# Convolution stage: operands turned round, rows stored to DRAM, and the power product's halves summed on VectorE

## The chip, the cores and the metric

The kernel runs on one core of a Trainium2 chip. The metric is the device time of one execution in microseconds (us), lower is better.

## What is computed

Sixteen sequences of 384 rows, each row 512 wide. 256 rows of a sequence are convolution kernels of a diagonal state-space model, 128 come from a small network on text positions. All go through two layers (a chunked state-space mixer, a ternary feed-forward, a linear attention, a mixture of experts). Cut to what matters here:

```python
# image rows: C is [16, 256, 64] complex, K is [16, 256, 512]
dt = exp(log_dt); dtA = A * dt
Ct = B * C / (1 - dtA / 2) * dt
dA = (1 + dtA / 2) / (1 - dtA / 2)
K = 2 * einsum('chn,hnl->chl', Ct, exp(log(dA) * l)).real
# text rows
h = relu(relu(pos * w1 + b1) @ w2 + b2) @ w3 + b3
h = concatenate([K, h], axis=1)
# the state-space mixer works on the normalised rows, its result is added to h
h = h + ssd(layernorm(h))
```

The power of dA at position l = 128 l1 + l0 is a product of two parts: V holds dA to the power l0 (128 positions), W holds Ct times dA to the power 128 l1 (4 values by 16 sequences). Real and imaginary parts of the 64 modes lie on 128 partitions, so that one product over partitions gives the real part.

## The kernel before

The kernel is a chain of stages with a barrier between them: convolution (tok_phase), state-space mixer (ssd_phase), feed-forward, attention, routing and experts. Only the first two are touched, and what is kept between them.

**tok_phase.** SyncE loads parameters, text inputs and C (L172 to L176). VectorE works out dA, its squares and the power tables (L228 to L300), with hT as scratch memory. Then a loop runs over 32 groups of eight channels, with two buffers. VectorE's step (L309 to L315) makes Wa and Wb, the two halves of W, sums them into Wa, and makes V1 and V2, the two halves of V, which it does not sum. TensorE's step (L209, L210) runs, for each channel, two products into the same place: V1 times W and V2 times W, with V as the stationary operand (128 columns) and W as the moving one (64 columns). ScalarE (L187) copies the 128x512 result into hT in SBUF, in another order of the axes, which keeps all 16 x 256 image rows transposed. A group's factors wait for the products of two groups earlier (K_ready), the products for the copy (K_copied). The text states (TextStates, L97 to L133) are made at the start and stay in SBUF as h2T; the last product with w3 is not made there.

**ssd_phase.** 48 tiles of 128 rows, three to a sequence: two of image rows, one of text rows. Each engine has its own program, a step per tile; within a step s.live(2) marks work for the tile two ahead, s.live(1) for the next, s.live(-1) for the one before. run_tiles peels six steps, then loops over six steps at a time. The queues, in the order of their instructions:

- SyncE: loads hT or text columns of a tile three ahead (L406, L409), stores a result (L417).
- TensorE: makes rows of tile t+2 from hT by four transposes, or the text rows by a product with w3 (h_rows, L688, L690), into the PSUM bank T0; four products L744; transposes of xn for t+1 (L699) and of Y for t-1 (L753); L760, the state update's product, which waits for xw_ready from GpSimd; then the output product L771 in four parts, the projections L718 and L719, and 64 small mixing products L780, interleaved.
- ScalarE: copies T0 into h (L488), four exponentials (L533), further copies, softplus and decays.
- VectorE: statistics of h for t+2 (L565 to L571); four mixing-matrix products (L619), each after an exponential; xn for t+2 (L579); state updates (L600, L606) and sums.
- GpSimd: for t+2 the power -0.5 (L439) and h plus bias (L442), then for tile t x_dt_decay (L468, sets xw_ready), then for t+1 D times x (L449), the wide product L453 and x times dt (L457).

h has two buffers, h_plus_bias six.

Of the kernel before, what the change touches and what calls it, by code (L numbers as in the profile page):

```python
# [15 lines left out]
P = 128  # L16
# [77 lines left out]
class TextStates:  # L94
# [3 lines left out]
    def __init__(self, nc, mem, ctx, h2T, w1, b1, w2, b2, pos):  # L98
        sem = lambda name: mem.sem("txt_" + name)
        sb = lambda name, shape, dt=F32: ctx.enter_context(nc.sbuf_tensor("txt_" + name, shape, dt))  # L100
        self.h2T, self.sources, self.n = h2T, (w1, b1, w2, b2, pos), B * TXT
        self.p, self.h1 = sb("pos", [P, self.n], I32), sb("h1T", [P, self.n])
        self.cols = sb("cols", [P, 2])
        self.b2c, self.w2 = sb("b2", [64, 1]), sb("w2", [P, 64])
        self.ps = ctx.enter_context(nc.psum_tensor("txt_ps", [64, self.n], F32))
        self.loaded, self.h1_ready, self.h2_ready, self.ones_set = (
            sem("loaded"), sem("h1_ready"), sem("h2_ready"), sem("ones_set"))

    def sync(self, sp):
        w1, b1, w2, b2, pos = self.sources  # L110
# [4 lines left out]
        sp.dma_start(self.w2[:, :], w2).then_inc(self.loaded, 16)  # L115

    def gpsimd(self, pool):
        pool.memset(self.h2T[64:65, :], 1.0).then_inc(self.ones_set, 1)
        pool.wait_ge(self.ones_set, 1)

    def scalar(self, act):
        act.wait_ge(self.loaded, 80)
        act.activation(self.h1[:, :], self.p[:, :], ACT.Relu, bias=self.cols[:, 1:2], scale=self.cols[:, 0:1])\
           .then_inc(self.h1_ready, 1)
        act.wait_ge(self.h2_ready, 1)
        act.activation(self.h2T[0:64, :], self.ps[:, :], ACT.Relu, bias=self.b2c[:, :])

    def tensor(self, pe):
# [4 lines left out]
        last.then_inc(self.h2_ready, 1)  # L133


def tok_phase(nc, mem, hT, c_ri, c_ir, log_dt, inv_a_real, a_imag, b_re, b_im, sign, text):
# [5 lines left out]
    with ExitStack() as ctx:  # L142
# [8 lines left out]
        flat = [hT[:, 2 * i:2 * i + 2].rearrange("p c l h -> p (c l h)") for i in range(4)]  # L151
        first = hT[:, 8].rearrange("p l h -> p (l h)")
# [4 lines left out]
        loaded, exped, factors_ready, k_ready, k_copied, c_loaded, w_made = [  # L157
            sem(n) for n in ("loaded", "exp_done", "factors_ready", "K_ready", "K_copied", "C_loaded", "W_products")]
        txt = TextStates(nc, mem, ctx, *text)
# [10 lines left out]
        def _(sp):  # L170
# [5 lines left out]
            sp.dma_start(x2[:, :, :], c_ir).then_inc(c_loaded, 16)  # L176

        @block.scalar
        def _(act):
# [5 lines left out]
            def step(g, u):  # L185
# [4 lines left out]
            with act.Fori(0, GROUPS // 2) as i:  # L190
                for u in range(2):
                    step(2 * i + u, u)
# [6 lines left out]
        def _(pe):  # L199
            txt.tensor(pe)  # L200

            def step(g, u, first):
# [16 lines left out]
        def _(dve):  # L219
# [84 lines left out]
            def step(g, u, first):  # L304
# [9 lines left out]
                dve.wait_ge(w_made, g + 1)  # L314
# [11 lines left out]
def ssd_phase(nc, mem, hT, h2T, h_out, w):  # L326
# [4 lines left out]
    with ExitStack() as ctx:  # L331
# [5 lines left out]
        w3b = sb("w3_b3", [65, D])  # L337
# [36 lines left out]
        tile_loaded = [sem(f"tile_loaded{i}") for i in range(3)]  # L374
        stored = [sem(f"stored{i}") for i in range(2)]
        names = ("h_in_psum h_copied var_ready rstd_ready xn_ready hb_ready xnT_in_psum xnT_copied "
# [4 lines left out]
        (h_in_psum, h_copied, var_ready, rstd_ready, xn_ready, hb_ready, xnT_in_psum, xnT_copied,  # L381
# [3 lines left out]

        hout_v = h_out.rearrange("(t p) n -> p t n", p=P)
# [4 lines left out]
        def _(sp):  # L391
            for dst, src in ((ident, w["ident"]), (uinc, w["uinc"]), (lst, w["lst"]), (u01, w["u01"]), (w3b, w["w3b"])):
# [9 lines left out]
            def load(s, d):  # L402

                k, b = s.slot(d, 3), s.lap(d, 3)
                if k < 2:
                    sp.dma_start(hTt[:, k], hT[:, bass.ds(b, 1), :, k * P:k * P + P].rearrange("p a l t -> p (a l) t"))\  # L406
                      .then_inc(tile_loaded[k], 16)
                else:
                    sp.dma_start(txs[:, :], h2T[:, bass.ds(b * P, P)]).then_inc(tile_loaded[2], 16)  # L409
# [16 lines left out]
        def _(pool):  # L426
# [6 lines left out]
            pool.wait_ge(consts, 16 * 16)  # L433
# [2291 lines left out]
```

## Time and profile before

| | |
|---|---|
| median of 3 runs | 3753.71 us (3753.62 to 3762.93) |
| the profiled execution | 3763.82 us, of which the span of the core's instructions 3762.1 us |
| TensorE busy | 3177.4 us (84%) |
| VectorE busy | 2257.3 us (60%) |
| ScalarE, GpSimd busy | 1358.5 us (36%), 1400.5 us (37%) |
| mean granted TensorE clock | 0.871 |

PE is TensorE's matrix part, PEld its weight loads, DVE is VectorE, ACT ScalarE, POOL GpSimd, SP SyncE (SPq its queue). L12 is line 12 of the kernel. A float32 matmul stands in the trace as two instructions of one shape, so 16 products are 32 instructions. PEclk is the granted clock of TensorE as a share of 2.4 GHz; 0.50 is 1.2 GHz. A bracket behind a row tells how long the engine stood idle before it and what ended that.

### The profile page before, as it was taken

The page shows a single profiled execution, that of the slowest core. Times are in us where ns is not written, and L with a number is a line of the kernel's source. Part 1 is how long each engine was busy: PE and PEld are TensorE (multiplying, and loading weights), DVE is VectorE, ACT ScalarE, POOL GpSimd, SP SyncE. Part 2 cuts the span into 40 slices and gives each one's busy share as a digit, 9 for nine tenths or more (in the row PEclk, how much of TensorE's full clock was granted, in tenths as well). Part 3 has the DMA queues.
Part 4 walks back from the last instruction along what each step waited for, and adds up shares of the span by engine and source line. Part 5 has one row for each costly group of instructions (what it writes and reads, how often), then busy time and mean ns, then how long its engine had stood idle before and what let it go on. Part 6 is the DMA issues. An engine that isn't in the chain of part 4 may idle for free. (4 is left out here: it accounts for less than half of the span.)

```text
span 3762.1 us, 67324 instructions
## 1 busy us (share of the span) xinstructions
PE 3177.4 (84%) x23439; PEld 1978.6 (53%) x23440; DVE 2257.3 (60%) x4288; ACT 1358.5 (36%) x2527; POOL 1400.5 (37%) x1501
## 2 busy tenths in 40 slices
PE   1997999999899945999999399999999457379899
PEld 0995555555555522444444166666666457234444
DVE  8664555565556568999997466666665655612122
ACT  0002433444344443777777233333332621011111
POOL 0003444454444404666665011111111011756565
PEclk6556999999999967999999699999999555689999
DMA  1001000000000040111110211111110456245455
GB/s 63 0 0 37 22 21 19 27 19 27 19 21 24 21 158 28 43 42 39 42 42 28 104 38 52 52 49 52 51 35 28 134 180 223 105 156 195 165 197 171
DMA packets 125838, 256.55 MB, mean 68 GB/s; under 512 B 21915, under 2 KB 42027, under 8 KB 122479
## 3 DMA queue, kind: packets, MB, share of 16 engines
q1 hardware_dynamic: 99960, 170.44, 13.2%
q0 software_dynamic: 25664, 82.99, 6.7%
q8 instruction: 166, 2.72, 0.3%
q14 instruction: 48, 0.39, 0.0%
HBM read 147.86 MB, written 100.27 MB: 66 GB/s over the span
## 5 line engine op out<-in xcount | busy, mean ns | idle before, releaser
L2611 PE MATMUL exp_ps<-expert_weights,exp_xT 128*128 x880 | 399.4, 597 | 1.6 <-ACT exp_xT L2563 1.6
L1075 POOL TENSOR_TENSOR ffn_val<-ffn_val,ffn_gate 128x512 f32<-128x512 f32 x192 | 244.1, 1271 | 193.9 <-DVE ffn_val L1190 167.4
L2585 DVE SCALAR_TENSOR_TENSOR exp_result<-exp_ps,gates_of_places,exp_row_pair 128x512 f32<-128x512 f32 x110 | 82.6, 751 | 348.7 <-PE exp_ps L2611 348.7
L780 PEld LDWEIGHTS ssd_ps<-ssd_x_dt,ssd_mixing_matrix 64*64 64x64 f32 x6144 | 205.1, 136 | 164.9 <-issue 164.7
L453 POOL TENSOR_TENSOR ssd_dA_steps<-ssd_dA,ssd_causal 128x2048 f32<-128x2048 f32 x48 | 187.7, 3911 | 258.4 <-DVE ssd_dA L591 258.4
L1767 PE MATMUL att_ps<-att_x_parts,att_qkv_ternary 128*128 128x384 bf16 x1536 | 271.3, 327 | 2.8 <-DVE att_x_parts L1629 2.5
L2611 PEld LDWEIGHTS exp_ps<-expert_weights,exp_xT 128*128 128x128 f32 x880 | 159.6, 191 | 161.3 <-issue 161.3
L2563 ACT ACTIVATE exp_xT<-exp_ps 128x512 f32<-128x512 f32 x110 | 65.7, 597 | 481.4 <-PE exp_ps L2601 481.4
L780 PE MATMUL ssd_ps<-ssd_x_dt,ssd_mixing_matrix 64*64 64x16 f32 x6144 | 232.9, 209 | 0.0
L771 PE MATMUL ssd_ps<-ssd_out_wT,ssd_YT 128*128 128x512 f32 x384 | 217.7, 651 | 9.0 <-DVE ssd_mixing_matrix L619 8.3
L209 PE MATMUL tok_ps<-tok_Wa,tok_V 128*128 128x64 f32 x512 | 162.4, 421 | 68.7 <-DVE tok_Wa L315 68.7
L619 DVE TENSOR_TENSOR ssd_mixing_matrix<-ssd_decay_matrix,ssd_CB_masked 128x512 f32<-128x512 f32 x192 | 203.1, 1094 | 27.1 <-ACT ssd_decay_matrix L533 25.1
L1278 PE MATMUL ffn_ps<-ffn_val_ternary,ffn_x_int_T 128*128 128x512 bf16 x768 | 198.0, 380 | 3.1 <-DVE ffn_val L1190 3.1
L1272 PE MATMUL ffn_ps<-ffn_gate_ternary,ffn_x_int_T 128*128 128x512 bf16 x768 | 198.1, 381 | 0.0
L1767 PEld LDWEIGHTS att_ps<-att_x_parts,att_qkv_ternary 128*128 128x128 bf16 x1536 | 149.5, 99 | 91.1 <-DVE att_x_parts L1629 2.9
L744 PE MATMUL ssd_ps<-ssd_dA_steps,ssd_strictly_later 128*128 128x512 f32 x384 | 197.2, 661 | 0.0
L1298 PE MATMUL ffn_ps<-ffn_out_ternary,ffn_hidden_int_T 128*128 128x512 bf16 x768 | 183.2, 382 | 10.3 <-ACT ffn_hidden_int_T L1128 4.4
L1115 ACT ACTIVATE ffn_val<-ffn_val,ffn_magic,ffn_hidden_scale 128x512 f32<-128x512 f32 x192 | 155.2, 808 | 83.5 <-DVE ffn_hidden_scale L1206 83.5
L1637 DVE TENSOR_TENSOR att_masked_scores<-att_ps,att_decay_mask 128x512 f32<-128x512 f32 x192 | 119.2, 683 | 95.6 <-PE att_ps L1793 95.6
L209 PEld LDWEIGHTS tok_ps<-tok_Wa,tok_V 128*128 128x128 f32 x512 | 139.8, 333 | 69.6 <-DVE tok_Wa L315 69.6
L210 PE MATMUL tok_ps<-tok_Wa,tok_V 128*128 128x64 f32 x512 | 162.4, 421 | 0.0
L1109 ACT ACTIVATE ffn_gate<-ffn_ps,ffn_scales 128x512 f32<-128x512 f32 x192 | 130.5, 679 | 81.9 <-PE ffn_ps L1273 81.9
(398 smaller groups left out, 6909.1 us busy)
## 6 DMA issues: line engine op xcount, KB each, us to landing
h<-ssd_result SPq DMA_DIRECT2D x48, 256.0 KB, 2.1
ffn_h<-h SPq DMA_DIRECT2D x48, 256.0 KB, 2.6
h<-ffn_result SPq DMA_DIRECT2D x48, 256.0 KB, 2.0
att_h<-h SPq DMA_DIRECT2D x16, 768.0 KB, 6.2
att_h_again<-h SPq DMA_DIRECT2D x16, 768.0 KB, 5.0
first_rows<-att_result SPq DMA_DIRECT2D x48, 256.0 KB, 2.1
rt_h<-first_rows SPq DMA_DIRECT2D x48, 256.0 KB, 3.9
first_rows<-rt_xn SPq DMA_DIRECT2D x48, 256.0 KB, 2.0
```

The costliest lines, as they stand in the source:

```text
L209: pe.matmul(o, v1[:, u, h, :], r, start=True, stop=False)
L453: pool.tensor_tensor(R[:, :, :], dA[:, p, :].unsqueeze(2).broadcast_to([P, HEADS, CH]), spread(u01[:, :], 1, HEADS), ALU.mult).then_inc(R_ ...
L619: tt(M[:, hh, :], E[:, hh, :], spread(CBm[:, :], 1, 8), ALU.mult).then_inc(M_ready, 1)
L744: pe.matmul(SG[i % 2][:, :], lst[:, :], R[:, 8 * i:8 * i + 8, :].rearrange("p h l -> p (h l)"), start=True, stop=True).then_inc(seg_in_psu ...
L771: last = pe.matmul(PO[:, :], YT[:, k, :], wo[:, k, :], start=(k == 0), stop=(k == KB - 1))
L780: last = pe.matmul(PY[r, HD * hh:HD * hh + HD], M[r, hh, :], xdt[r, p, HD * hh:HD * hh + HD], start=True, stop=True)
L1075: tt(vp[:, s.slot(0, 2), c], vp[:, s.slot(0, 2), c], gp[:, c], ALU.mult).then_inc(product_ready, 1)
L1272: pe.matmul(psG[q % 2][:, :], x[:, k, :], gq[:, k, quarter(q)], start=(k == 0), stop=False)
L1278: last = pe.matmul(psV[q % 2][:, :], x[:, k, :], vq[:, k, quarter(q)], start=(k == 0), stop=(k == KB - 1))
L1298: last = pe.matmul(psO[:, :], hT[:, k, :], oq[:, k, :], start=(k == 0), stop=(k == HB - 1))
L1767: last = pe.matmul(bank[:, 0:SEQ], wqkv[:, k, col + P * b:col + P * b + P], xs[:, p, part, k, :], start=(part == 0 and k == 0), stop=(part ...
L2611: last = pe.matmul(Y[s.slot()][:, :], xT[:, s.slot(0, 2), k, :], wall[:, k, bass.ds(e, 1), :].rearrange("p a n -> p (a n)"), start=(k == 0 ...
```

## The change

In the convolution stage TensorE's operands change places: W is stationary (64 columns), V moves (128 columns), and V's halves are summed on VectorE first, so that one product per channel is left. Two channels share a block of columns of the bank, one on partitions 0 to 63 and one on 64 to 127. ScalarE copies the bank as it lies into a small two-buffer tile, and SyncE stores it from there with eight transfers a group into a DRAM tensor h0 of plain rows. The text rows are finished here too, by 16 products with w3, copied and stored. The state-space stage loads tiles of h0 straight into h, which now has three buffers, up to five tiles ahead; the transposes, text products and copies that made h are gone. In GpSimd's program h plus bias waits for xn of the same tile. VectorE's scratch memory is a tile of its own in place of hT.

```diff
@@ TextStates @@
     def scalar(self, act):
-        act.wait_ge(self.loaded, 80)
+        act.wait_ge(self.loaded, 96)
...
+        for b in range(B):
+            act.wait_ge(self.rows_in_psum, b + 1)
+            if b >= 2:
+                act.wait_ge(self.stored[b % 2], 16 * (b // 2))
+            act.activation(self.out[:, b % 2, :], self.psR[b % 2][:, :], ACT.Copy).then_inc(self.rows_copied, 1)
     def tensor(self, pe):
...
+        for b in range(B):
+            if b >= 2:
+                pe.wait_ge(self.rows_copied, b - 1)
+            pe.matmul(self.psR[b % 2][:, :], self.h2[:, TXT * b:TXT * b + TXT], self.w3b[:, :], start=True, stop=True)\
+              .then_inc(self.rows_in_psum, 1)
+    def store(self, sp):
+        for b in range(B):
+            sp.wait_ge(self.rows_copied, b + 1)
+            sp.dma_start(self.rows[b, TOK:SEQ, :], self.out[:, b % 2, :]).then_inc(self.stored[b % 2], 16)
@@ tok_phase, SyncE @@
+            def step(g, u):
+                sp.wait_ge(k_copied, g + 1)
+                group = rows[:, bass.ds(g * HG, HG), :].rearrange("c (q two) (l n) -> two l c q n", two=2, l=L1)
+                for two in range(2):
+                    for l in range(L1):
+                        at = 64 * two + 16 * l
+                        sp.dma_start(group[two, l], kept[at:at + 16, u]).then_inc(stored[u], 16)
@@ tok_phase, ScalarE @@
-                act.activation(hT[:, :, :, bass.ds(g * HG, HG)],
-                               psK[u][:, :].rearrange("p (h l c) -> p c l h", h=HG, l=L1), ACT.Copy)\
-                   .then_inc(k_copied, 1)
+                if lap is not None:
+                    act.wait_ge(stored[u], 16 * 2 * L1 * lap)
+                act.activation(kept[:, u].rearrange("p q n -> p (q n)"), psK[u][:, :], ACT.Copy).then_inc(k_copied, 1)
@@ tok_phase, TensorE @@
-                for h in range(HG):
-                    o = psK[u][:, h * 64:h * 64 + 64]
-                    r = wa[:, u, h].rearrange("p l c -> p (l c)")
-                    pe.matmul(o, v1[:, u, h, :], r, start=True, stop=False)
-                    last = pe.matmul(o, v2[:, u, h, :], r, start=False, stop=True)
+                for q in range(HG // 2):
+                    for two in range(2):
+                        h = 2 * q + two
+                        last = pe.matmul(psK[u][64 * two:64 * two + 64, L0 * q:L0 * q + L0],
+                                         wa[:, u, h].rearrange("p l c -> p (l c)"), v1[:, u, h, :],
+                                         start=True, stop=True)
@@ tok_phase, VectorE @@
-                dve.wait_ge(w_made, g + 1)
+                dve.drain()
+                tt(v1[:, u], v1[:, u], v2[:, u], A)
                 tt(wa[:, u], wa[:, u], wb[:, u], A).then_inc(factors_ready, 1)
@@ ssd_phase, SyncE @@
+                sp.dma_start(h[:, s.slot(d, 3), :], hin_v[:, bass.ds(s.t(d), 1), :].rearrange("p a n -> p (a n)"))\
+                  .then_inc(h_loaded[s.slot(d, 3)], 16)
             def step(s):
-                if s.live(3) and (not s.static or s.c >= 0):
-                    sp.wait_ge(h_in_psum, s.t(1))
-                    load(s, 3)
+                if s.live(5):
+                    sp.wait_ge(xn_ready, s.t(3))
+                    sp.wait_ge(hb_ready, s.t(3))
+                    load(s, 5)
@@ ssd_phase, GpSimd, head @@
                 if s.live(d - 6):
                     pool.wait_ge(result_ready, s.t(d - 5))
-                pool.tensor_tensor(hb[:, s.slot(d, 6), :], h[:, s.slot(d, 2), :], orow[:, :], ALU.add).then_inc(hb_ready, 1)
+                pool.wait_ge(xn_ready, s.t(d + 1))
+                pool.tensor_tensor(hb[:, s.slot(d, 6), :], h[:, s.slot(d, 3), :], orow[:, :], ALU.add).then_inc(hb_ready, 1)
@@ ssd_phase, ScalarE: h_copy and its calls are gone @@
-                act.activation(h[:, s.slot(d, 2), :], T0[:, :], ACT.Copy).then_inc(h_copied, 1)
@@ ssd_phase, VectorE, stats @@
-                dve.wait_ge(h_copied, s.t(d + 1))
+                dve.wait_ge(h_loaded[s.slot(d, 3)], 16 * (s.lap(d, 3) + 1))
@@ ssd_phase, TensorE: h_rows and its calls are gone @@
-                if k < 2:
-                    for l in range(KB):
-                        last = pe.transpose(T0[:, P * l:P * l + P], hTt[:, k, l, :], ident[:, :])
-                else:
-                    last = pe.matmul(T0[:, :], txs[:, :], w3b[:, :], start=True, stop=True)
...
                     pe.wait_ge(Y_ready, s.t())
-                    if s.live(2):
-                        pe.wait_ge(h_copied, s.t(3))
+                    pe.wait_ge(proj_copied, s.t() + 1 if s.live(0) else s.t())
+                    if s.live(0):
+                        pe.wait_ge(dA_ready, s.t(1))
```

## Rows read from the trace of the kernel before

**Rows 1.** Busy time by stretch; behind the engines PEclk, DMA share, GB/s.

```profile
83.00:308.00 225.00, 218.72 (x1024) 218.53 (x1024) 133.75 (x161) 19.11 (x32) 0.00 (x0) 0.50 0.00 0
340.00:1352.00 1012.00, 929.30 (x8663) 552.37 (x8662) 591.31 (x884) 414.25 (x991) 476.82 (x281) 0.95 0.07 21
```

**Rows 2.** Time line of VectorE, convolution stage: start, duration, instruction, idle before.

```profile
72.49 1.22 DVE L288 TENSOR_TENSOR tok_dA_high_im<-image_rows_T 128x1024 f32<-128x1024 f32 x1
73.78 0.61 DVE L285 TENSOR_TENSOR image_rows_T<-tok_G_re,tok_V 128x256 f32<-128x256 f32 x1
...
83.65 0.69 DVE L309 TENSOR_TENSOR tok_Wa<-tok_C_re_im,tok_G_re 128x512 f32<-128x512 f32 x1
...
86.00 1.22 DVE L312 TENSOR_TENSOR tok_V<-tok_dA_low_im,tok_dA_high_im 128x1024 f32<-128x1024 f32 x1
87.13 0.68 DVE L315 TENSOR_TENSOR tok_Wa<-tok_Wa,tok_Wb 128x512 f32<-128x512 f32 x1
87.73 0.68 DVE L309 TENSOR_TENSOR tok_Wa<-tok_C_re_im,tok_G_re 128x512 f32<-128x512 f32 x1
...
129.35 0.69 DVE L309 TENSOR_TENSOR tok_Wa<-tok_C_re_im,tok_G_re 128x512 f32 x1 [2.65 <-PE tok_ps L210]
```

**Rows 3.** Time line of ScalarE, the convolution stage's last copy.

```profile
306.71 0.60 ACT L187 ACTIVATE image_rows_T<-tok_ps 128x512 f32 x1 [6.23 <-PE tok_ps L210]
```

**Rows 4.** Time line of SyncE's queue: a load of text columns, two stores.

```profile
1084.88 0.89 SPq L409 DMA_DIRECT2D ssd_text_tile<-text_states_T  x1
...
3089.53 0.33 SPq L2221 DMA_DIRECT2D first_rows<-rt_xn  x1
3090.04 0.33 SPq L2221 DMA_DIRECT2D second_rows<-rt_xn  x1
```

**Rows 5.** DMA issues: count, KB each, median us to landing.

```profile
h<-ssd_result SPq DMA_DIRECT2D x48, 256.0 KB, 2.1
```

**Rows 6.** Time line of TensorE, the state-space stage's first instruction.

```profile
321.73 1.09 PE L688 MATMUL ssd_ps<-ssd_identity,ssd_hT_tile 128*128 128x128 f32 x4 [15.14 <-DMA ssd_hT_tile<-image_rows_T]
```

**Rows 7.** Time line of all engines over one tile of the state-space stage.

```profile
1064.79 0.66 PE L688 MATMUL ssd_ps<-ssd_identity,ssd_hT_tile 128*128 128x128 f32 x4
...
1065.28 3.69 PE L744 MATMUL ssd_ps<-ssd_dA_steps,ssd_strictly_later 128*128 128x512 f32 x8
...
1069.01 0.60 ACT L533 ACTIVATE ssd_decay_matrix<-ssd_ps 128x512 f32<-128x512 f32 x1 [0.26 <-PE ssd_ps L744]
...
1069.83 1.50 POOL L468 TENSOR_TENSOR ssd_x_dt_decay<-ssd_x_dt,ssd_decays 128x512 f32<-128x512 f32 x1
...
1071.47 1.12 PE L760 MATMUL ssd_ps<-ssd_x_dt_decay,ssd_B_C_rows 128*128 128x512 f32 x2 [1.62 <-POOL ssd_x_dt_decay L468]
...
1084.97 0.66 PE L688 MATMUL ssd_ps<-ssd_identity,ssd_hT_tile 128*128 128x128 f32 x4
```

**Rows 8.** Single lines, whole run: ns min/median/max, first and last start.

```profile
L619 DVE TENSOR_TENSOR ssd_mixing_matrix<-ssd_decay_matrix,ssd_CB_masked x192: 678/867/1816, 342.8 to 1337.9; 128x512 f32<-128x512 f32 x192
L600 DVE TENSOR_TENSOR ssd_states_decayed<-ssd_states,ssd_decays x80: 684/686/689, 348.7 to 1338.6; 64x512 f32<-64x512 f32 x80
L579 DVE TENSOR_SCALAR ssd_xn<-ssd_h,ssd_mean_var,ssd_rstd x48: 532/1276/1486, 325.5 to 1302.5; 128x512 f32<-128x512 f32 x48
L442 POOL TENSOR_TENSOR ssd_h_plus_bias<-ssd_h,ssd_out_bias x48: 1249/1354/1808, 325.4 to 1297.3; 128x512 f32<-128x512 f32 x48
L453 POOL TENSOR_TENSOR ssd_dA_steps<-ssd_dA,ssd_causal x48: 3616/4037/4122, 335.0 to 1326.3; 128x2048 f32<-128x2048 f32 x48
L468 POOL TENSOR_TENSOR ssd_x_dt_decay<-ssd_x_dt,ssd_decays x48: 1057/1504/1540, 344.1 to 1333.9; 128x512 f32<-128x512 f32 x48
```

**Rows 9.** TensorE at the lower clock: time line at a loop head, one stretch.

```profile
596.00 2.05 PE L690 MATMUL ssd_ps<-ssd_w_b,ssd_text_tile 65*128 65x512 f32 x2 [3.64 <-issue]
597.85 5.60 PE L744 MATMUL ssd_ps<-ssd_dA_steps,ssd_strictly_later 128*128 128x512 f32 x8
...
448.20:461.00 12.80, 12.80 (x98) 7.65 (x98) 3.25 (x6) 1.96 (x5) 4.63 (x2) 0.50 0.13 42
```

More of the change, by code:

```diff
@@ L132, in tensor, with tok_phase @@
                              start=True, stop=True)
-        last.then_inc(self.h2_ready, 1)
-def tok_phase(nc, mem, hT, c_ri, c_ir, log_dt, inv_a_real, a_imag, b_re, b_im, sign, text):
+        last.then_inc(self.h2_in_psum, 1)
+        pe.wait_ge(self.h2_ready, 1)
+        pe.wait_ge(self.ones_set, 1)
+        for b in range(B):
[3 more added lines that the diff above has]
+              .then_inc(self.rows_in_psum, 1)
+def tok_phase(nc, mem, h_out, c_ri, c_ir, log_dt, inv_a_real, a_imag, b_re, b_im, sign, text):
     sem = lambda name: mem.sem("tok_" + name)
@@ L149, in tok_phase @@
         pr, pi = sb("G_re", [P, TOK, L1]), sb("G_im", [P, TOK, L1])
-        flat = [hT[:, 2 * i:2 * i + 2].rearrange("p c l h -> p (c l h)") for i in range(4)]
-        first = hT[:, 8].rearrange("p l h -> p (l h)")
+        products, first = sb("products", [P, 4, 8 * TOK]), sb("dA", [P, 2 * TOK])
+        flat = [products[:, i, :] for i in range(4)]
+        kept = sb("K", [P, 2, HG // 2, L0])
         ex = sb("exps", [P, 2, TOK])
@@ L156, in tok_phase @@
         psK = [ctx.enter_context(nc.psum_tensor(f"tok_ps{i}", [P, 512], F32)) for i in range(2)]
-        loaded, exped, factors_ready, k_ready, k_copied, c_loaded, w_made = [
-            sem(n) for n in ("loaded", "exp_done", "factors_ready", "K_ready", "K_copied", "C_loaded", "W_products")]
-        txt = TextStates(nc, mem, ctx, *text)
+        loaded, exped, factors_ready, k_ready, k_copied, c_loaded = [
+            sem(n) for n in ("loaded", "exp_done", "factors_ready", "K_ready", "K_copied", "C_loaded")]
+        stored = [sem(f"stored{i}") for i in range(2)]
+        rows = h_out.rearrange("(c r) n -> c r n", r=SEQ)
+        txt = TextStates(nc, mem, ctx, *text, rows)
         block = ctx.enter_context(nc.Block())
@@ L176, in _ @@
             sp.dma_start(x2[:, :, :], c_ir).then_inc(c_loaded, 16)
+            txt.store(sp)
+            def step(g, u):
[5 more added lines that the diff above has]
+                        sp.dma_start(group[two, l], kept[at:at + 16, u]).then_inc(stored[u], 16)
+            with sp.Fori(0, GROUPS // 2) as i:
+                for u in range(2):
+                    step(2 * i + u, u)
+            for u in range(2):
+                sp.wait_ge(stored[u], 16 * 2 * L1 * (GROUPS // 2))
+                sp.wait_ge(txt.stored[u], 16 * (B // 2))
         @block.scalar
@@ L183, in _, with step @@
             txt.scalar(act)
-            def step(g, u):
+            def step(g, u, lap):
                 act.wait_ge(k_ready, g + 1)
-                act.activation(hT[:, :, :, bass.ds(g * HG, HG)],
-                               psK[u][:, :].rearrange("p (h l c) -> p c l h", h=HG, l=L1), ACT.Copy)\
-                   .then_inc(k_copied, 1)
-            with act.Fori(0, GROUPS // 2) as i:
+                if lap is not None:
+                    act.wait_ge(stored[u], 16 * 2 * L1 * lap)
+                act.activation(kept[:, u].rearrange("p q n -> p (q n)"), psK[u][:, :], ACT.Copy).then_inc(k_copied, 1)
+            for g in range(2):
+                step(g, g, None)
+            with act.Fori(1, GROUPS // 2) as i:
                 for u in range(2):
-                    step(2 * i + u, u)
+                    step(2 * i + u, u, i)
         @block.gpsimd
@@ L373, in ssd_phase @@
         consts, cst, a_exp = sem("consts"), sem("const_set"), sem("A_exp")
-        tile_loaded = [sem(f"tile_loaded{i}") for i in range(3)]
+        h_loaded = [sem(f"h_loaded{i}") for i in range(3)]
         stored = [sem(f"stored{i}") for i in range(2)]
-        names = ("h_in_psum h_copied var_ready rstd_ready xn_ready hb_ready xnT_in_psum xnT_copied "
+        names = ("var_ready rstd_ready xn_ready hb_ready xnT_in_psum xnT_copied "
                  "proj_in_psum proj_copied softplus_ready dA_ready R_ready xdt_ready dx_ready decay_in_psum "
@@ L420, in _ @@
                 load(Step(0, t, U, True), 0)
+            for t in range(2):
+                sp.wait_ge(xn_ready, t + 1)
+                sp.wait_ge(hb_ready, t + 1)
+                load(Step(0, t + 3, U, True), 0)
             run_tiles(sp, 0, TILES + 1, U, step, peel=6, drop=6)
@@ L711, in project @@
                     pe.wait_ge(YT_copied, s.t(d - 1))
[L712 to L715 removed]
+                if s.live(d - 1):
+                    pe.wait_ge(proj_copied, s.t(d))
                 o = T0[:, 2 * P:2 * P + 2 * NS + HEADS]
```

96 lines of the change are left out of this document (30 added, 66 removed).

## The prediction

> **What bounds the kernel now.** I read the busy time by stretch first. The change touches two stages: the convolution (to 307 us) and the state-space stage (to about 1358 us); the stages behind keep their code, and I set them at nothing. From 83 to 308 us TensorE is busy 218.7 of 225 us at the lower granted clock, 0.50 (1.2 GHz) [rows 1]: 32 groups of eight channels, 6.83 us each. From 340 to 1352 us it is busy 929 of 1012 us at a mean clock of 0.95 [rows 1]. So TensorE sets the pace in both, and the next view is the time line: what each engine waits for inside one group and one tile.
>
> In the convolution VectorE makes a group's factors in 4.08 us (one group's first product starts at 83.65, the next one's at 87.73) and then stands 2.65 us until TensorE frees a buffer [rows 2]. In the state-space stage a tile with image rows takes 1084.97 - 1064.79 = 20.18 us [rows 7]. TensorE waits once in it: 1.62 us ahead of L760, for GpSimd's x_dt_decay (L468). From L760 to the next tile's first transpose there are 13.50 us of TensorE work without a gap [rows 7]. Hence a tile lasts as long as the way to L760 plus 13.5 us, and whatever delays L468 on GpSimd delays the tile.
>
> **Convolution stage.** TensorE loses the second of two products per channel: 16 matmuls a group become 8, each with 64 instead of 128 weight columns and 128 instead of 64 moving ones. Nothing here shows this form. The old one takes 6.83 / 16 = 0.43 us at clock 0.50. The new one lies between that (if loading and streaming share their time) and 0.54 us (moving columns doubled, weight columns halved, if they add up as they do for old forms): 3.4 to 4.3 us a group; I take 4.3. VectorE gains a sum over 128x1024, 1.13 us by the step from L312 to L315 (86.00 to 87.13) [rows 2], and a drain in place of a semaphore wait. A drain behind a sum of this size makes 1.29 us of 1.14 (72.49 to 73.78) [rows 2], so 0.15; bounds 0 and 0.3. VectorE needs 4.08 + 1.13 + 0.15 = 5.36 us a group, over TensorE's 4.3: the bound passes to VectorE and a group costs 5.36, not 6.83.
>
> ScalarE's copy stays one instruction of 0.6 us. SyncE gets eight stores of 32 KB per group, each of 64 pieces of 512 bytes. Two neighbouring stores of a loop start 0.51 us apart (3089.53, 3090.04), and the issue of a load in 512-byte pieces takes 0.89 us [rows 4]: 8 x 0.51 = 4.1 us a group, bounds 3.4 and 7.1; I take 4.1, for these too are stores to DRAM in a loop. That hides under 5.36 us; cover would be gone from 0.67 us an issue. A store lands after about 2.1 us [rows 5], and the copy that waits for it comes two groups later, 10.7 us, so that wait is free.
>
> The end of the stage before is 306.71 + 0.60 = 307.3 us [rows 3]. After: 83.65 + 32 x 5.36 = 255.2; last products 4.3, copy 0.6, eight issues 4.1, landing 2.1: 266.3. **Gain 41 us.** Bounds: 47 with no drain cost and the quickest issue, and a loss of about 15 where issues take 7.1.
>
> The text rows (16 products of 65x512, 16 copies, 16 stores) move into this stage. Even at the lower clock a product of that form takes 2.05 us [rows 9], 16 of them 33 us; they are ready to start near 21 us and TensorE's first channel product comes at about 88, so they end in its idle time: nothing. On SyncE they stand ahead of the image stores but behind nothing late. Uncovered they would cost 33 us.
>
> **State-space stage, start.** The first tile's transposes wait 15.14 us for loads, start at 321.73 [rows 6] and are followed by a copy. The load of h now feeds the statistics directly; it queues behind the same constants. That takes out about 1.1 + 0.6 us, and as much again for the third tile's text product: **gain 4 us**, bounds 0 and 6. The three loads of h move as many bytes as the loads they replace.
>
> **State-space stage, tile.** Gone from TensorE: the transposes (0.49 us, 1064.79 to 1065.28 [rows 7]; about twice that for a text tile), from ScalarE a copy of 0.6 us. Added is a wait on GpSimd between L439 and L442: h_plus_bias (tile t+2) must wait for xn of tile t+2, which VectorE makes only after the four mixing-matrix products of tile t. Queued behind that waiting instruction is exactly L468, which TensorE waits for. Count from the first L744 (1065.28). The fourth exponential starts at 3.73 and takes 0.60 [rows 7]; the fourth product follows: 0.68 us, the shortest of its line, since GpSimd stands still now (the longest, beside a busy GpSimd, take up to 1.82 [rows 8]); this gives 5.01. xn: 0.53, again the shortest [rows 8]: 5.55. h_plus_bias: 1.25, the shortest [rows 8]. But VectorE starts L600, 0.69 us [rows 8] with two SBUF inputs, just ahead of it; the same neighbour stretches GpSimd's L453 from 3.62 to its median of 4.04 us [rows 8], so I add 0.42: 7.22. L468 with VectorE idle: 1.06 [rows 8]: 8.28. L760 starts 0.14 later, as now (1069.83 + 1.50 to 1071.47): 8.42. A tile is 8.42 + 13.50 = 21.92 us against 20.18: +1.74, and about 1.3 for the text tiles, which save more in transposes; 1.65 on average. Only tiles 0 to 45 have it (two ahead there must be a tile). **Loss 46 x 1.65 = 76 us**; bounds 57 (without the 0.42) and 90 (all of L600 waited for).
>
> The last comes from a page too. The Trainium skill (SBUF — State Buffer, section "SBUF: two separate sides") has VectorE and GpSimd take their shared ports as an exclusive lock for a whole instruction; by it h_plus_bias waits out the 0.64 us left of L600, and the loss would be 86 us, not 76.
>
> **The clock.** TensorE's work ahead of L760 ends at 1071.47 - 1.62 = 1069.85 [rows 7], 4.6 us after the first L744, so it idles 8.42 - 4.6 = 3.8 us in each tile, where it idled 1.6. The trace has one kind of idle time of that length in this stage, at the head of the loop over six tiles: after 3.64 us idle the clock is at its lower level, and the eight L744 matmuls behind take 5.60 us [rows 9] where they take 3.69 at the upper one [rows 7]: 1.9 us lost. The 1.6 us gaps show nothing of the kind. After the new idle come L760, L771 and L718, dense work of 3 us at the upper level, so a fall costs from 0 to 3.0; I take 1.9 in 46 tiles, 87 us. Some falls happen now in the mixing part (448.2 to 461.0 us at 0.50 [rows 9]); that one costs half of 12.8 us, and others of the kind are shorter. They depend on how the tile's phases fall; I credit 10 us. **Loss 77 us net**, bounds -20 and 140.
>
> The Trainium skill (TensorE: Matmul & The Clock Gate, section "HAM oscillation — how this bites in real kernels") describes the same: where each round of a loop leaves the array idle long enough, the clock drops again in every round and the next burst starts cold. By that rule no tile is spared; rows of this case alone leave it at four chances in five.
>
> **Sum.** -41 - 4 + 76 + 77 = +108 us on the profiled execution's 3763.8 us, 10 above the median; I take the difference over to the median: 3753.7 + 108 = 3862 us.
>
> **Rivals.**
> A, the clock holds (15%): the idle ahead of L760 doesn't bring the clock down. For: the 1.6 us gaps never did. Against: 3.8 us is as long as the gap that did. -41 - 4 + 76 = +31: 3785 us.
> B, faster (8%): xn comes early enough that L468 is hardly late, if the exponentials run ahead now that ScalarE copies no h and GpSimd's two steps take 1.05 us each. Then L760 starts at about 7.4, +0.7 a tile, +32 us; with no clock loss and the present falls gone (-20): -41 - 4 + 32 - 20 = -33: 3721 us. It decides from where the way to L760 grows by less than 45 / 46 = 1.0 us a tile with the clock holding. Against it: the four L744, at 0.88 us each, set the pace of the exponentials, and they are untouched.
> C, the convolution gains nothing or loses (10%): issues of 0.89 us, or products that take twice the old time. +41 to +56 on the forecast: about 3910 us. For: issues in these rows range from 0.33 to 0.89 us [rows 4].
> D, the clock stays low through the mixing part in every tile (7%): then half of 12.8 us, 6.4 us a tile, in place of 1.9: +207 on the forecast, 4070 us. Against it: after the loop-head idle the clock was back within one tile.
>
> **How the numbers follow.** Forecast 60%: 3862, own range 3825 to 3900. A 15%, B 8%, C 10%, D 7%. For 8 in 10 I reach down to A and up to C, leaving out B and D: 3775 to 3925 us. A measurement of this kernel can tell about 0.3% (11 us) from no change. Faster by more: three quarters of B, 0.06. Within: the rest of B and the lower edge of A, 0.04. Slower: 0.90.
>
> **What would show it.** Right: in the convolution VectorE without waits at 5.3 to 5.5 us a group, TensorE waiting for it, the last store landing near 266 us. In the tile L442 waiting for xn, L760 waiting 3.5 to 4 us for L468, its start at 8.4 us after the first seg product, a mean clock in the stage clearly under 0.95, and 23 to 24 us a tile. Wrong: SyncE issues above 0.67 us each; L468 done before xn; a clock still at 0.95 with the long wait in place (rival A); a gap of another engine behind L760, which I set at none.

## Result and profile after

The changed kernel takes 3905.61 us (median of 4 runs, 3898.14 to 3911.14); the kernel before took 3758.32 us in the same comparison (4 runs, 3753.62 to 3764.51). The ratio is 1.039, 95% interval 1.036 to 1.042: slower. The forecast was 3862 us, 44 us low: the time lies inside the range for 8 in 10 (3775 to 3925) and 6 us above the forecast's own range (3825 to 3900). By the number alone rival C, at about 3910 us, is nearer; only the traces tell the two apart.

The profiled execution of the changed kernel took 3911.14 us, its span is 3909.4 us. Its page, part 1 (busy time of each engine) and the clock line of part 2:

```profile
PE 3119.9 (80%) x22799; PEld 1860.3 (48%) x22800; DVE 2192.8 (56%) x4320; ACT 1339.4 (34%) x2495; POOL 1371.1 (35%) x1501
...
PEclk6558988897897996899999889999999655679999
```

TensorE is busy 57.5 us less than before and the kernel is 147 us longer. The windows view by stretch shows where (columns as in [rows 1]); the first two stretches answer to it, the third is the whole state-space stage, and the last lies inside one tile and the next:

```profile
83.00:308.00 225.00, 82.27 (x612) 62.84 (x612) 179.42 (x215) 28.82 (x57) 15.00 (x16) 0.52 0.26 53
...
340.00:1352.00 1012.00, 842.42 (x7022) 498.43 (x7020) 408.91 (x740) 324.68 (x797) 377.88 (x239) 0.87 0.07 22
...
265.00:1494.00 1229.00, 1012.15 (x8544) 599.46 (x8544) 498.26 (x897) 392.37 (x961) 457.37 (x293) 0.87 0.07 23
...
563.00:617.00 54.00, 48.31 (x339) 29.15 (x338) 14.44 (x29) 12.96 (x34) 13.96 (x8) 0.63 0.05 16
```

From 340 to 1352 us TensorE was busy 929 us at a mean clock of 0.95; now 842 us at 0.87. The stages behind have the same code: from first to last instruction the feed-forward takes 718 us in both, the attention stage 853 instead of 843. The 147 us between the spans are:

| part | forecast | measured |
|---|---|---|
| start of the state-space stage (308.4 to 264.9 us) | -41 | -43.5 |
| its first tile | -4 | -3.6 |
| its 47 tile periods (995.1 to 1178.4 us) | +76, clock +77 | +183.3 |
| all the rest, mostly the attention stage | 0 | +11 |

**The convolution.** The time lines of VectorE and of TensorE in the changed kernel, one group and the start of the next, which answer to [rows 2]:

```profile
83.32 0.69 DVE L350 TENSOR_TENSOR tok_Wa<-tok_C_re_im,tok_G_re 128x512 f32<-128x512 f32 x1
...
85.66 1.22 DVE L352 TENSOR_TENSOR tok_V<-tok_dA_low_im,tok_dA_high_im 128x1024 f32<-128x1024 f32 x1
86.96 1.23 DVE L355 TENSOR_TENSOR tok_V<-tok_V 128x1024 f32<-128x1024 f32 x1
88.10 0.68 DVE L356 TENSOR_TENSOR tok_Wa<-tok_Wa,tok_Wb 128x512 f32<-128x512 f32 x1
88.70 0.69 DVE L350 TENSOR_TENSOR tok_Wa<-tok_C_re_im,tok_G_re 128x512 f32<-128x512 f32 x1
```

```profile
88.84 1.97 PE L249 MATMUL tok_ps<-tok_V,tok_Wa 128*64 128x128 f32 x16 [39.39 <-DVE tok_Wa L356]
94.22 1.97 PE L249 MATMUL tok_ps<-tok_V,tok_Wa 128*64 128x128 f32 x16 [3.41 <-DVE tok_Wa L356]
```

VectorE never waits; a group takes 94.22 - 88.84 = 5.38 us, and TensorE waits 3.41 us of it. The drain costs 86.96 - 85.66 - 1.14 = 0.16 us. SyncE's eight stores of a group, by the view of their line (issue ns, shortest, median, longest, and the landing time), take 0.32 us each:

```profile
L208 SPq DMA_DIRECT2D h<-tok_K x256: 315/316/367, 91.6 to 262.0; - x128
...
DMA to landing us min/median/max: 1.6/1.6/2.5
```

But their starts lie 0.50 us apart, and that is what answers to the 0.51 us of the forecast. The last copy and the last three issues (three in 1.32 us):

```profile
257.56 0.60 ACT L227 ACTIVATE tok_K<-tok_ps 128x512 f32<-128x512 f32 x1 [4.62 <-PE tok_ps L249]
...
260.96 1.32 SPq L208 DMA_DIRECT2D h<-tok_K  x3
```

Eight take about 4.0 us (the last eight run from 258.33 to 262.29), under VectorE's 5.38: no bound.

**A tile.** The time line of the changed kernel through one tile, the counterpart of [rows 7]:

```profile
976.50 3.80 PE L753 MATMUL ssd_ps<-ssd_dA_steps,ssd_strictly_later 128*128 128x512 f32 x8
...
980.57 0.60 PE L763 MATMUL ssd_ps<-ssd_identity,ssd_Y 128*128 128x128 f32 x4
980.96 0.69 DVE L648 TENSOR_TENSOR ssd_mixing_matrix<-ssd_decay_matrix,ssd_CB_masked 128x512 f32<-128x512 f32 x1 [0.17 <-ACT ssd_decay_matrix L564]
...
981.57 0.54 DVE L608 TENSOR_SCALAR ssd_xn<-ssd_h,ssd_mean_var,ssd_rstd 128x512 f32<-128x512 f32 x1
982.14 0.69 DVE L629 TENSOR_TENSOR ssd_states_decayed<-ssd_states,ssd_decays 64x512 f32<-64x512 f32 x1
982.25 1.69 POOL L482 TENSOR_TENSOR ssd_h_plus_bias<-ssd_h,ssd_out_bias 128x512 f32<-128x512 f32 x1 [2.87 <-DVE ssd_xn L608]
983.91 1.05 POOL L508 TENSOR_TENSOR ssd_x_dt_decay<-ssd_x_dt,ssd_decays 128x512 f32<-128x512 f32 x1
...
985.10 1.42 PE L770 MATMUL ssd_ps<-ssd_x_dt_decay,ssd_B_C_rows 128*128 128x512 f32 x2 [3.93 <-POOL ssd_x_dt_decay L508]
986.31 1.91 PE L781 MATMUL ssd_ps<-ssd_out_wT,ssd_YT 128*128 128x512 f32 x2
```

Read the brackets upward from L770: TensorE stands 3.93 us for x_dt_decay (L508), which stands behind h plus bias (L482), which stood 2.87 us for xn (L608), which comes behind the last mixing-matrix product (L648). L770 starts 985.10 - 976.50 = 8.60 us after the first product of the tile. Its two instructions (one float32 product) take 1.42 us and the next two 1.91; at the upper clock such a pair takes 1.02 (experiment e3 below). The waits view of TensorE over the stage shows that this is one wait, in 46 tiles:

```profile
PE ssd_ps L770 <- POOL ssd_x_dt_decay L508: 180.9, 46, 4.3
...
PE ssd_ps L753 <- issue: 12.3, 5, 3.4
```

In most tiles the lower clock ends with the first products behind the wait, but not in all. From the 54 us with a mean clock of 0.63 above:

```profile
569.22 1.97 PE L781 MATMUL ssd_ps<-ssd_out_wT,ssd_YT 128*128 128x512 f32 x2
571.12 1.89 PE L790 MATMUL ssd_ps<-ssd_x_dt,ssd_mixing_matrix 64*64 64x16 f32 x32
...
584.05 6.56 PE L753 MATMUL ssd_ps<-ssd_dA_steps,ssd_strictly_later 128*128 128x512 f32 x8 [1.68 <-issue]
```

The output product that takes 1.02 us at the upper clock takes 1.97, and the eight products of the next tile's start 6.56 instead of 3.80.

For the experiments the stage is measured in tile periods, from the end of one tile's last product, L742 (L731 in the kernel before), to the end of the next's. The way runs from the tile's first L753 product (L744 before) to the start of the state product L770 (L760 before), the rest from there to the end of the period; both are medians. Low-clock stretches are those granted 0.50 that begin inside the 47 periods: their number and their sum.

| kernel | 47 periods, us | median period | way to the state product | rest | TensorE idle ahead of it, sum | low-clock stretches, us |
|---|---|---|---|---|---|---|
| before | 995.1 | 20.18 | 6.08 | 13.57 | 52.2 | 11, 88.7 |
| after | 1178.4 | 23.79 | 8.60 | 15.26 | 180.9 | 54, 290.1 |
| e1_wait_alone | 1223.0 | 24.19 | 8.50 | 15.25 | 180.9 | 56, 324.3 |
| e2_no_wait | 949.4 | 19.57 | 6.07 | 13.57 | 47.9 | 6, 54.6 |
| e3_bias_after | 890.1 | 18.18 | 4.51 | 13.74 | 0.0 | 6, 51.2 |
| e7_filled_wait | 1068.0 | 22.03 | 8.53 | 13.57 | 20.2 | 6, 51.2 |
| e4_sum_alone | 987.5 | 20.08 | 6.08 | 13.57 | 54.2 | 9, 75.1 |
| e5_turned_alone | 1195.1 | 23.79 | 8.60 | 15.26 | 180.9 | 57, 317.4 |
| e6_both_mended | 896.8 | 18.18 | 4.51 | 13.74 | 0.1 | 7, 64.9 |
| e8_ports_apart | 1159.3 | 23.36 | 8.17 | 15.25 | 160.8 | 50, 283.3 |

### The profile page after: what moved, and what is told of

It is laid out like the page before. It is cut to its first block and busy times, and to the rows that moved or that the text cites. A ratio compares the mean times of both kernels' runs of the same rounds, so it can differ in the third digit from the quotient of the medians.

```text
span 3909.4 us, 66944 instructions
## 1 busy us (share of the span) xinstructions
PE 3119.9 (80%) x22799; PEld 1860.3 (48%) x22800; DVE 2192.8 (56%) x4320; ACT 1339.4 (34%) x2495; POOL 1371.1 (35%) x1501
## 5 line engine op out<-in xcount | busy, mean ns | idle before, releaser
L781 PE MATMUL ssd_ps<-ssd_out_wT,ssd_YT 128*128 128x512 f32 x384 | 258.6, 763 | 0.9 <-ACT ssd_YT L572 0.7
L790 PE MATMUL ssd_ps<-ssd_x_dt,ssd_mixing_matrix 64*64 64x16 f32 x6144 | 240.9, 213 | 0.0
L753 PE MATMUL ssd_ps<-ssd_dA_steps,ssd_strictly_later 128*128 128x512 f32 x384 | 206.2, 685 | 13.0 <-issue 12.3
L770 PE MATMUL ssd_ps<-ssd_x_dt_decay,ssd_B_C_rows 128*128 128x512 f32 x96 | 65.9, 773 | 180.9 <-POOL ssd_x_dt_decay L508 180.9
L635 DVE TENSOR_TENSOR ssd_states<-ssd_states_decayed,ssd_ps 64x512 f32<-64x512 f32 x80 | 54.9, 687 | 247.8 <-PE ssd_ps L770 169.2
L1306 PE MATMUL ffn_ps<-ffn_out_ternary,ffn_hidden_int_T 128*128 128x512 bf16 x768 | 183.3, 383 | 10.3 <-ACT ffn_hidden_int_T L1136 4.4
L249 PE MATMUL tok_ps<-tok_V,tok_Wa 128*64 128x128 f32 x512 | 63.2, 427 | 144.9 <-DVE tok_Wa L356 144.9
L648 DVE TENSOR_TENSOR ssd_mixing_matrix<-ssd_decay_matrix,ssd_CB_masked 128x512 f32<-128x512 f32 x192 | 133.3, 695 | 66.9 <-ACT ssd_decay_matrix L564 63.9
```

What stands on the lines that cost most here:

```text
L648: tt(M[:, hh, :], E[:, hh, :], spread(CBm[:, :], 1, 8), ALU.mult).then_inc(M_ready, 1)
L753: pe.matmul(SG[i % 2][:, :], lst[:, :], R[:, 8 * i:8 * i + 8, :].rearrange("p h l -> p (h l)"), start=True, stop=True).then_inc(seg_in_psu ...
L781: last = pe.matmul(PO[:, :], YT[:, k, :], wo[:, k, :], start=(k == 0), stop=(k == KB - 1))
L790: last = pe.matmul(PY[r, HD * hh:HD * hh + HD], M[r, hh, :], xdt[r, p, HD * hh:HD * hh + HD], start=True, stop=True)
L1306: last = pe.matmul(psO[:, :], hT[:, k, :], oq[:, k, :], start=(k == 0), stop=(k == HB - 1))
```

## Experiments

The first four ran beside the kernel before at 3756.69 us (7 runs), the other four at 3763.17 us (7 runs).

**e1, the wait alone, in the kernel before.** It tells the wait from the new way of the data.

```diff
@@ before.py, GpSimd, head(s, d) @@
+                pool.wait_ge(xn_ready, s.t(d + 1))
                 pool.tensor_tensor(hb[:, s.slot(d, 6), :], h[:, s.slot(d, 2), :], orow[:, :], ALU.add).then_inc(hb_ready, 1)
```

> The kernel before, with one added wait: GpSimd's h plus bias (L442) waits for xn of its tile. Theory (the added wait is the whole loss of the state-space stage): L760 starts about 8.6 us after the first L744 instead of 6.1, the clock falls in the idle time ahead of it, a tile takes about 24.3 us instead of 20.2, the run 3940 to 3970 us. Rival 1 (the loss comes from the new data path: rows through DRAM, missing transposes): within 10 us of the kernel before. Rival 2 (the chain costs, the clock doesn't): about 3870 us with a mean clock in the stage near 0.95.

Measured: 3967.33 us, ratio 1.056 (1.054 to 1.057), 211 us over the kernel before. The waits view has the same total as the changed kernel:

```profile
PE ssd_ps L761 <- POOL ssd_x_dt_decay L469: 180.9, 46, 4.3
```

One line that computes nothing costs more than the whole change. It also holds up TensorE in the code that still makes h by transposes (a tile is 24.19 us, not 23.79). So the new wait, not the DRAM path, is what slows the stage.

**e2, the changed kernel without that wait.**

```diff
@@ after.py, GpSimd, head(s, d) @@
-                pool.wait_ge(xn_ready, s.t(d + 1))
```

> The changed kernel without the added wait on xn; h plus bias again follows L478. Theory: x_dt_decay is ready about 6.0 us after the end of the sums, a tile takes 19.6 to 20.0 us, the short clock falls in every tile are gone, and with 47 us saved in the convolution and the stage's start the run takes 3670 to 3700 us. Rival 1 (data path): above 3850 us.

Measured: 3686.4 us, ratio 0.981 (0.980 to 0.983). The wait for var_ready ahead of it already orders h's load. The 47 periods take 949.4 us, 46 under before. Low-clock stretches number 6, against 54 in the changed kernel and 11 in the kernel before. The median period is 0.61 us under before, 28 us in 46 tiles; the rest goes with 34 us less at the lower clock (54.6 against 88.7).

**e3, h plus bias behind x_dt_decay, wait kept.**

```diff
@@ after.py, GpSimd, step(s) @@
                     pool.tensor_tensor(heads(xw[:, :]), heads(xdt[:, p, :]), wide(dec[:, p, 1, :]), ALU.mult).then_inc(xw_ready, 1)
+                if s.live(2):
+                    plus_bias(s, 2)
                 if s.live(1):
                     scans(s, 1)
```

(plus_bias holds the waits and the sum that head loses.)

> The changed kernel with the wait kept, but h plus bias and its wait moved behind x_dt_decay in GpSimd's order. Theory (what hurts is not the wait but that x_dt_decay is queued behind it): TensorE has next to no idle time ahead of L760, a tile takes 18.1 to 18.8 us, the run 3610 to 3650 us, below the version without the wait. Rival (the wait itself, or late h plus bias for the result sum, costs): no faster than the version without the wait.

Measured: 3628.71 us, ratio 0.967 (0.965 to 0.969). Its time line:

```profile
686.78 3.80 PE L758 MATMUL ssd_ps<-ssd_dA_steps,ssd_strictly_later 128*128 128x512 f32 x8
...
689.64 1.40 POOL L510 TENSOR_TENSOR ssd_x_dt_decay<-ssd_x_dt,ssd_decays 128x512 f32<-128x512 f32 x1
691.29 1.02 PE L775 MATMUL ssd_ps<-ssd_x_dt_decay,ssd_B_C_rows 128*128 128x512 f32 x2
...
692.80 1.71 POOL L484 TENSOR_TENSOR ssd_h_plus_bias<-ssd_h,ssd_out_bias 128x512 f32<-128x512 f32 x1 [1.75 <-DVE ssd_xn L613]
```

GpSimd still waits (1.75 us for xn), but x_dt_decay is done ahead of it, TensorE stands for nothing, and a tile takes 18.18 us, 2.0 under before. It is not the wait that hurts but what is queued behind it.

**e7, the wait's idle time filled.** It parts the two terms of the forecast: TensorE keeps waiting for x_dt_decay, but runs four products meanwhile whose results nobody reads (the state product overwrites them; nothing of the computation is left out).

```diff
@@ after.py, TensorE, step @@
                 if s.live(0):
-                    pe.wait_ge(xw_ready, s.t(1))
                     if s.live(-1):
                         pe.wait_ge(state_ready, 2 * s.t())
+                    if s.live(2):
+                        for _ in range(4):
+                            pe.matmul(PK[:, :], ident[:, :], wo[:, 0, :], start=True, stop=True)
+                    pe.wait_ge(xw_ready, s.t(1))
                     pe.matmul(PK[:, :], rows_bd[:, p, 2, :], xw[:, :], start=True, stop=True).then_inc(kv_ready, 1)
```

> The changed kernel with four matmuls of 128x512, whose results nobody reads, put into TensorE's idle time ahead of L770 (3.5 of the 3.9 us). The wait for GpSimd stays as long as it was. Theory (about half of the stage's loss is the clock): no clock fall ahead of L770, rest of the tile 13.6 instead of 15.3 us, a tile 22.1 instead of 23.8 us, mean clock in the stage above 0.95, the run 3790 to 3825 us. Rival (the clock costs nothing, the waiting is all): within 10 us of the changed kernel's 3906 us, or slower.

Measured: 3810.04 us, ratio 1.015 (1.014 to 1.017), 96 us under the changed kernel with 184 more products in the program. Its time line, then its window over the stage (0.96 is the mean granted clock):

```profile
382.35 3.60 PE L771 MATMUL ssd_ps<-ssd_out_wT,ssd_identity 128*128 128x512 f32 x8
386.37 1.12 PE L773 MATMUL ssd_ps<-ssd_x_dt_decay,ssd_B_C_rows 128*128 128x512 f32 x2 [0.42 <-POOL ssd_x_dt_decay L508]
387.33 1.02 PE L784 MATMUL ssd_ps<-ssd_out_wT,ssd_YT 128*128 128x512 f32 x2
```

```profile
265.00:1384.00 1119.00, 1057.70 (x8912) 600.82 (x8912) 499.42 (x897) 392.38 (x961) 458.75 (x290) 0.96 0.08 25
```

The state product still starts 8.53 us after the tile's first L753 product, and yet the rest of the tile is back at 13.57 us. So of the changed kernel's periods, filling the wait gives back 1178.4 - 1068.0 = 110 us of clock. The other 1068.0 - 995.1 = 73 us are the longer way on GpSimd, less the transposes that are gone, and less what e7 saves on the kernel before by its shorter time at the lower clock (51.2 against 88.7 us; at half speed worth up to 19 us, an estimate). The median period parts them without that: 22.03 - 20.18 = 1.85 us, 85 us in 46 tiles. Against the kernel before, then, the 183 us are 73 to 85 us of way and 98 to 110 us of clock.

**e4, the sum alone, in the kernel before.** V1 and V2 are summed on VectorE and TensorE makes one product per channel in the old form (V stationary), nothing else (the semaphore w_made, then without use, goes too).

```diff
@@ before.py, VectorE step @@
-                dve.wait_ge(w_made, g + 1)
+                dve.drain()
+                tt(v1[:, u], v1[:, u], v2[:, u], A)
@@ before.py, TensorE step @@
-                    pe.matmul(o, v1[:, u, h, :], r, start=True, stop=False)
-                    last = pe.matmul(o, v2[:, u, h, :], r, start=False, stop=True)
+                    last = pe.matmul(o, v1[:, u, h, :], r, start=True, stop=True)
```

> The kernel before, with V's halves summed on VectorE and one product per channel; operands in their old places, no stores, state-space stage as before. Theory (the sum is what shortens the convolution, since VectorE at 5.37 us a group is the bound in either form): TensorE needs 8 x 0.43 = 3.4 us a group, VectorE 5.37, the stage's last copy ends near 259 us instead of 307, the run 3705 to 3715 us. Rival (it takes the turned operands): the group stays above 6 us, within 15 us of the kernel before.

Measured: 3707.21 us, ratio 0.983 (0.978 to 0.989). The last copy of its convolution stage and a TensorE group:

```profile
153.44 3.67 PE L209 MATMUL tok_ps<-tok_Wa,tok_V 128*128 128x64 f32 x16 [1.78 <-DVE tok_Wa L314]
...
259.28 0.60 ACT L187 ACTIVATE image_rows_T<-tok_ps 128x512 f32 x1 [4.70 <-PE tok_ps L209]
```

The stage ends at 259.9 us: the sum brings the whole convolution gain without turned operands and without the way over DRAM.

**e5, turned operands without the sum, in the changed kernel.**

```diff
@@ after.py, VectorE step @@
-                tt(v1[:, u], v1[:, u], v2[:, u], A)
@@ after.py, TensorE step @@
-                    for two in range(2):
-                        h = 2 * q + two
...
-                                         start=True, stop=True)
+                    for v in (v1, v2):
+                        for two in range(2):
+                            h = 2 * q + two
+                            last = pe.matmul(psK[u][64 * two:64 * two + 64, L0 * q:L0 * q + L0],
+                                             wa[:, u, h].rearrange("p l c -> p (l c)"), v[:, u, h, :],
+                                             start=(v is v1), stop=(v is v2))
```

> The changed kernel without the sum of V's halves: two products per channel, accumulated, in the turned form; the rest as changed. Theory (the turned form is so cheap, 8 products in 1.97 us on two halves of the columns side by side, that the sum isn't needed and costs VectorE 1.14 us a group): TensorE 3.9 us, VectorE 4.08 to 4.25 us a group, last copy near 221 us instead of 258, the run 3865 to 3875 us. Rival (accumulating pairs don't run side by side): 6.8 us a group, the run about 3950 us.

Measured: 3868.53 us, ratio 1.026 (1.021 to 1.031), 37 us under the changed kernel: the convolution ends at 230.5 us instead of 262.3. Two groups on TensorE, then the windows view of 88 to 220 us:

```profile
151.84 3.68 PE L250 MATMUL tok_ps<-tok_V,tok_Wa 128*64 128x128 f32 x32 [1.40 <-DVE tok_Wa L356]
156.28 1.97 PE L250 MATMUL tok_ps<-tok_V,tok_Wa 128*64 128x128 f32 x32 [0.76 <-ACT tok_K L227]
```

```profile
88.00:220.00 132.00, 81.02 (x990) 71.61 (x986) 129.23 (x154) 18.00 (x31) 0.00 (x0) 0.80 0.32 59
```

All sixteen products of a group fit into 3.68 us even at the lower clock, where the old form took 6.83. VectorE sets 4.25 to 4.35 us a group here, and SyncE's eight issues take 4.0 of them, so the next bound is near; beside the turned operands the sum buys nothing but 1.1 us more of VectorE's time in each group. Sum and turned operands are alternatives, and the change pays for both.

**e6, e3 and e5 together.**

```diff
@@ after.py, VectorE step of the convolution @@
-                tt(v1[:, u], v1[:, u], v2[:, u], A)
@@ after.py, TensorE step of the convolution: as in e5 @@
@@ after.py, GpSimd, step(s): as in e3 @@
+                if s.live(2):
+                    plus_bias(s, 2)
```

> The changed kernel without the sum of V's halves and with h plus bias behind x_dt_decay on GpSimd. Theory: the two gains add, 3629 - 37 = 3592 us, 3580 to 3600. Rival (the stage's stores or SyncE's issue become the bound at 4.2 us a group): 3610 us or more.

Measured: 3586.14 us, ratio 0.952 (0.947 to 0.957): 177 us under the kernel before and 319 under the changed one. In the windows view its 947 us of state-space stage keep TensorE busy for 905 at a mean clock of 0.95:

```profile
234.00:1181.00 947.00, 905.04 (x8544) 534.23 (x8544) 514.48 (x897) 392.39 (x961) 471.89 (x293) 0.95 0.09 30
```

**e8, VectorE's L629 moved away from h plus bias.** It tests the 0.42 us that the forecast added for the neighbour.

```diff
@@ after.py, VectorE, step @@
+                    dve.wait_ge(xw_ready, s.t(1))
                     decayed(s, 0)
```

> The changed kernel, with VectorE's decayed states (L629) held back until x_dt_decay is ready, so that it no longer starts just ahead of GpSimd's h plus bias. Theory (the two share ports to SBUF): h plus bias 1.25 instead of 1.69 us, L770 0.44 us earlier, a tile 23.3 instead of 23.8 us, the run about 3885 us. Rival (h plus bias is slow for another reason): 1.69 us as before, within 8 us of the changed kernel.

Measured: 3867.8 us, ratio 1.024 (1.018 to 1.031). By the view of its line (ns of one: shortest, median, longest), first in the changed kernel, then in e8:

```profile
L482 POOL TENSOR_TENSOR ssd_h_plus_bias<-ssd_h,ssd_out_bias x48: 1261/1693/1759, 279.9 to 1433.6; 128x512 f32<-128x512 f32 x48
```

```profile
L482 POOL TENSOR_TENSOR ssd_h_plus_bias<-ssd_h,ssd_out_bias x48: 1261/1262/1275, 280.1 to 1415.2; 128x512 f32<-128x512 f32 x48
```

The median falls from 1.69 to 1.26 us, and the tile from 23.79 to 23.36: 0.43 us, 20 us in 46 tiles, as the row said. The two medians are 38 us apart, but the runs of e8 spread over 49 us (3844.82 to 3893.54), so only the 20 of the tiles are shown. The Trainium skill (SBUF — State Buffer, section "SBUF: two separate sides") has the two engines take the shared ports for a whole instruction. In the tile above, L629 had 0.58 us left when L482 started, so by that rule L482 would take 1.26 + 0.58 = 1.84 us; it took 1.69. The direction agrees, and the measured size decides.

## Why the prediction was right, and where it was off

**The bound and the convolution: right.** TensorE set the pace of both stages. VectorE's group was forecast at 5.36 us and takes 5.38, the eight issues at 4.1 us and take 4.0. The gain was forecast at 41 us and is 43.5: the last group's products take 1.98 us instead of 4.3 and a store lands after 1.6 instead of 2.1; 32 groups of 5.38 give back some of it.

**TensorE's turned form: missed, with little effect here.** The step put 3.4 to 4.3 us a group between its bounds and took 4.3; the group takes 1.97 at a granted clock of 0.50. It was built on single products, loading and streaming, and left out what the change describes: two channels have halves of the output's partitions to themselves. Eight products in 1.97 us are 0.25 us each, where one of 128 stationary columns at this clock takes 0.43. The trace shows the overlap: from 88.84 us on, the sixteen instructions start in pairs, the two of a pair 7 ns apart and each over 0.4 us long, and a pair follows every 0.21 us, where the old form starts one instruction every 0.21 us. So two channels take the 0.43 us of one old product. The Trainium skill (TensorEngine Tiling (Array Packing), section "When to Use Tiling") lists this case, a stationary operand of at most 64 columns, as twofold column tiling. The miss cost the sum only the 2.3 us of the last group, since VectorE sets the pace, but it hid the better choice that e5 shows.

**The text rows: right.** The 16 products lie in TensorE's idle time, from 22.5 to 49.5 us:

```profile
22.48 26.97 PE L152 MATMUL txt_psR<-txt_w_b,txt_h2T 65*128 65x512 f32 x32 [2.05 <-ACT txt_h2T L134]
```

**The start of the state-space stage: right,** -3.6 us against -4.

**The way to the state product: right.** Forecast 8.42 us, measured 8.60; idle 3.8 and 3.93; h plus bias 1.67 and 1.69, of which e8 shows 0.43 to be VectorE's neighbour (forecast 0.42); in all +76 and, by e7, +73 to +85 us.

**The clock: right in kind, too small.** Rival A (the clock holds) is out: all but one of the 46 tiles slow down, and e7 shows that the idle time is what does it. The Trainium skill (TensorE: Matmul & The Clock Gate, section "HAM oscillation — how this bites in real kernels") says as much, a drop in each round; the trace agrees with 15.26 us of rest instead of 13.57. Per tile it is 1.69 us where I took 1.9, from another row. 46 x 1.69 = 78 us against the 87 of the forecast. What failed is the last step, "I credit 10 us" for the falls that were there before, and with it the clock term: 77 us in the forecast, 98 to 110 measured. Where the wait was filled these falls did shrink (51.2 us at the lower clock in e7, 88.7 before), but beside the wait the few long ones grew. There are six stretches of 17 to 20.5 us at the lower clock, in three pairs (tiles 11 and 12, 23 and 24, 35 and 36); the two tiles of the first pair take 31.2 us (first L753 product at 552.81 to the next tile's at 584.05) and 32.3 us (to 616.34). This is rival D's mechanism, the clock staying low through the mixing part, in some tiles where I asked only whether in all or none. Of the 110 us that e7 gives back, 78 are the ordinary falls and the remaining 32 these. The three pairs lie across heads of the loop over six tiles: TensorE's idle time "issue" ahead of L753 comes at tiles 12, 18, 24, 30 and 36.

A reading was off too. The window that [rows 9] shows of a long fall ends at 461.0 us, but the fall goes on: the granted clock is 0.51 on average from 448.2 to 465.5 us. And there is a second one as long (0.51 from 516.4 to 533.7 us), where the forecast took the others to be shorter.

**The stages behind: a little off.** I set them at nothing; the attention stage, whose code is the same, took 10 us more. In the profiled executions it took 840 to 845 us in the kernel before, e1, e4, e5 and e6, and 853 to 857 us in the changed kernel, e2, e3, e7 and e8. The two groups do not overlap, so it may be more than scatter, but no run tells why the same code takes two lengths. That cause is open.

**Rivals B and C.** B wanted L508 hardly late; in the tile above it stands behind a wait of 2.87 us. C wanted issues of 0.89 us or products of twice the old time; the issues come every 0.50 us and a product takes less than 0.6 of the old time. That the time is close to C's 3910 us is chance.

**The 44 us between forecast and time.** The tile periods took 30 us more than the 153 forecast for them, the stages behind 11 more, what lies ahead of the periods 2 less, and the kernel before was itself 5 us slower than its median in the forecast.

So the change holds two gains and one loss. The convolution is 43.5 us shorter, and with the new way of h the tiles are 46 us shorter (e2), 28 of them in the usual tile and the rest with fewer falls of the clock. A single wait, put ahead of x_dt_decay, turns a gain of 70 us (e2, 3756.69 - 3686.4) into a loss of 147.

## What to carry to other kernels

When a change adds a wait to an in-order engine, find the next instruction in its queue that another engine needs, and put that first: moving one small operation behind it was worth 277 us here (3905.61 to 3628.71). Where the bound engine gets a longer idle time in every round, price the clock behind it beside the idle time itself, and expect some rounds to pay several times as much as the usual one. Where two remedies are aimed at the same engine, try each alone: after the first one, the second may only load the next engine.

## What the runs showed of the hardware that I had not expected

- Two products with 64 stationary columns each, written to different halves of the partitions, overlap: 8 products of 128x128 moving data take 1.97 us at a granted clock of 0.50, 16 take 3.68 at the lower and 1.97 at the upper clock (e5). Their instructions start in pairs, 7 ns apart.
- The clock in the convolution isn't only a matter of how busy TensorE is. The kernel before is busy 218.7 of 225 us and was granted 0.50 throughout [rows 1]; e5 is busy 81 of 132 us and was granted 0.80. Why was not tried.
- Idle time filled with products that nobody reads gave back 96 us (e7). The clock still fell at the five loop heads, for 6.8 us each, and once for 17.1 us elsewhere.
- Not settled: why the long falls come at three of the five loop heads, why the attention stage has two lengths, and what of e8's 38 us lies beyond the 20 of its tiles. No experiment was made on any of them.
